# The head of a two-layer graph attention kernel: x loaded first, wq and wk split in column pieces, idle products ahead

## The chip, the cores and the metric

The kernel runs on one core of a Trainium2 chip. The metric is the device time of one execution in microseconds (us). A core has five engines that run beside each other and meet through semaphores: TensorE (PE: matrix products; PEld: its weight loads), VectorE (DVE), ScalarE (ACT), GpSimd (POOL) and SyncE (SP), which here issues all DMAs.

## The reference

x is 128 graphs of 64 nodes with 384 features (8192 tokens); adj says which nodes of a graph are joined. Two layers follow each other, each with a residual and a layer norm:

```
q, k, v = x@Wq+bq, x@Wk+bk, x@Wv+bv              # 6 heads of 64
p   = softmax(q k^T / 8 + (adj ? 0 : -9e15))
x   = layernorm(x + (p v)@Wf + bf)
h   = x@W1 (12 heads of 32);  t = tanh(h)
a   = leaky(t.w_src + (t.w_dst)^T, 0.2), -999 where no edge;  p = softmax(a)
o   = elu(p h + b1);  g = sigmoid(x@H^T + hb)
x   = layernorm(x + g*o + (1-g)*x)
```

## The kernel before, in words

**Tiles and steps.** The tokens go through in 32 tiles of 256 (C = 256, four graphs). The work on a tile is spread over five steps; step T does the first stage of tile T (`on(0)`: q, k, v and scores), the second of tile T-1, and so on to T-4. `steps` (from L249) unrolls the first six steps, runs the middle ones in a loop, and unrolls the end. Each engine runs its own hand-written order of operations inside `step`; they meet by counted semaphores. There is no planner: what is written first on an engine is done first.

**Products in three parts.** f32 products are made of fp32r parts. A matrix M is split in a high half (an activation `Copy` to fp32r) and a low half (M minus the high half, a subtraction on VectorE or GpSimd). `product` (L877 to L879) issues, for each of three blocks of 128 contracted features, hi*hi, hi*lo and lo*hi: nine products. q and k of a tile are made by column piece m = 0, 1, 2 (128 output features each), in banks 1, 0, 1: nine products for q and nine for k each time. Piece 2 uses bank 1 again and waits until ScalarE has copied q and k of piece 0 out (`q_out`, L503, into qT; `k_out`, L509, into kT; these add the biases). v uses banks 0 and 1 and waits for the copies of piece 1, then of piece 2.

**The head.** SyncE issues, in this order: wq, x of tile 0, adj of tile 0, wk, the bias columns (`load_biases`: bq, bk, bv, hb; four small ones of b1; bf broadcast to 128 rows as bf_rep), wf, then wv once one weight is split (it lands where wq did, in space lent by p1T), x, adj and xtok (the tile's tokens by rows) for the next tile, w1 once wk's place (`stage`) is free, hw once wv's is free, and eight small loads of the terms' weights. Each weight is 590 KB, x and xtok of a tile 393 KB.

ScalarE waits for all 15 constants of GpSimd (`CONSTS`), makes one small Exp (`warm`), the high halves of wq and wk (`high_half`, L485), then xh of tile 0 (`x_high`, L497), the high half of wv, waits for all bias loads and for six small results of VectorE (`s_prep`), and enters its steps. In step 0 its order is q_out(0), k_out(0), x_high of tile 1, q_out(1), k_out(1), q_out(2), k_out(2), then the high halves of wf, w1 and hw in this order (`weights_high`), then the copies of v.

VectorE makes the low halves of wq and wk (`low_half`, L667), waits for all bias loads, makes the bv_rep columns and the small bias forms (L859 to L862), tile 0's mask bias (`edge_bias`, L675), then the low halves of wv, wf, w1 and hw, then bias0 = bv@Wf + bf (L867, after TensorE's bias product L901), and only then enters its steps, the first work of which is `scores_out` (L683). GpSimd sets ten constants, selects the diagonal of ident (L382), marks four row groups (L387, L390), and makes xl of tile 0 (`x_low`, L403). TensorE waits for the constants, for both low halves (`s_split` 2) and for xl.

Of the kernel before, what the change touches and what calls it, by code (L numbers as in the profile page):

```python
# [6 lines left out]
def graph_attention_pair(nc, x_tok, x_feat, adj_heads, adj_nodes, wq, bq, wk, bk, wv, bv, wf, bf,  # L7
# [18 lines left out]
    P = 128  # L26
    TOKENS, D = x_tok.shape
    N = adj_nodes.shape[0]
    KT = D // P
# [15 lines left out]
    BIAS_LOADS = 16 * (4 + P // DH1 + 1)  # L45
    BIAS0_READY = 7


# [7 lines left out]
    with ctx:  # L56
# [6 lines left out]
        def sem(name):  # L63
# [58 lines left out]
        warm = sb("warm", [P, 1])  # L122
        stage = sb("stage", [P, KT, D])

# [40 lines left out]
            a1[:, :, :].rearrange("p j t -> p (j t)"), p1T[:, :, :, :, :].rearrange("p g h j n -> p (g h j n)")))  # L165
        stage_1 = stage[:, :, :]
        stages = {"wq": stage_0, "wk": stage_1, "wv": stage_0, "wf": wf_full, "w1": stage_1, "hw": stage_0}
        ORDER = list(stages)

        def head3(b):  # L170
# [97 lines left out]
        def _(sp):  # L268
# [4 lines left out]

            def load_biases():
                for col, b in ((bq_col, bq), (bk_col, bk), (bv_col, bv), (hb_col, hb)):
                    sp.dma_start(col[:, :], b.rearrange("(k p) -> p k", p=P), allow_slow_non_contiguous=True).then_inc(s_bias_load, 16)
                for q in range(HEADS_PER_TILE):
                    sp.dma_start(b1_col[q * DH1:(q + 1) * DH1, :], b1.rearrange("(e o) -> e o", o=1), allow_slow_non_contiguous=True).then_inc(s_bias_load, 16)
                sp.dma_start(bf_rep[:, :], bf.rearrange("(o n) -> o n", o=1).broadcast_to([P, D])).then_inc(s_bias_load, 16)
# [12 lines left out]

            def load(T, par, on, k):
# [4 lines left out]
                sp.dma_start(xt[i][:, :, :], x_feat.rearrange("(k p) t -> p k t", p=P)[:, :, bass.ds(tok, C)]).then_inc(s_x_in[i], 16)  # L298
                wait(sp, s_mask, T, on, k + 2, 1, 1)
                sp.dma_start(adj[i][:, :], adj_heads[:, bass.ds(tok, C)]).then_inc(s_adj_in[i], 16)  # L300
# [31 lines left out]
            def step(T, par, on):  # L332
                if not isinstance(T, int):
                    for k in (-2, -1, 2, 4):
                        sp.compute_val(offset(T, k))
                        for t in range(KT):
                            sp.compute_val(offset(T, k) * 4)
                    for per, n, k in ((1, 1, 0), (1, 1, 1), (2, 2, 4), (1, 1, 4), (1, 1, 2), (2, 2, 3), (16 * KT, 16 * KT, 2)):
                        sp.compute_val(upto(T, k, per, n))
                if on(-2):  # L340
                    load(T, par, on, -2)
                if on(-1):
                    load_tokens(T, par, on, -1)
                if on(2):
                    load_adj1(T, par, on, 2)
                if on(2):
                    exchange(T, par, on, 2)
                if on(4):
                    i, tok = par, offset(T, 4)
                    wait(sp, s_res, T, on, 4, 2, 2)  # L350
                    sp.dma_start(out[bass.ds(tok, C), :].rearrange("(g p) n -> p g n", p=P),
                                 res[i][:, :, :]).then_inc(s_out[i], 16)

            load_weight(0, wq)
# [15 lines left out]
        def _(pool):  # L370
# [291 lines left out]
        def _(dve):  # L662
            def low_half(n):

                hi, lo = W[ORDER[n]]
                dve.wait_ge(s_high, n + 1)
                dve.tensor_tensor(lo[:, :, :], stages[ORDER[n]], hi[:, :, :].bitcast(F32), ALU.subtract).then_inc(s_split, 1)  # L667

# [184 lines left out]

            for n in range(2):
                low_half(n)
# [7 lines left out]
            edge_bias(-1, 1, lambda k: k == -1)  # L863
            for n in range(2, len(ORDER)):
                low_half(n)
# [5 lines left out]
        def _(pe):  # L871
# [32 lines left out]
            def step(T, par, on):  # L904
                prev = 1 - par
                for m in range(KT):
                    if on(0):
                        if not on(1):
                            pe.wait_ge(s_split, 2)
# [7 lines left out]
                        fm = slice(m * P, (m + 1) * P)  # L917
                        b = bank[1 - m % 2]
                        product(b[:, 0:C], weight("wq", fm), tokens(xh[par], xl[par], slice(0, C)))
                        product(b[:, C:2 * C], weight("wk", fm), tokens(xh[par], xl[par], slice(0, C))).then_inc(s_qk, 1)  # L920
                    if on(3) and m == 0:
# [19 lines left out]
                if on(0):  # L941
                    if not on(1):
                        pe.wait_ge(s_split, 3)

# [30 lines left out]
                if on(2):  # L975
                    if not on(3):
                        pe.wait_ge(s_split, len(ORDER))
                        pe.wait_ge(s_terms_load, 16 * 2 * HEADS_PER_TILE)
# [12 lines left out]
                if on(1):  # L991
                    if not on(2):
                        pe.wait_ge(s_split, 4)
                    for g in range(G):
# [26 lines left out]
                if on(3):  # L1021
# [44 lines left out]
```

## Time and profile before

| | |
|---|---|
| Median of 3 runs | 963.6 us (963.29 to 964.33) |
| The profiled execution | 962.95 us, its span 960.2 us |
| PE busy | 879.2 us, 92% of the span |
| DVE, ACT, POOL busy | 728.1, 620.7, 523.4 us |
| Mean granted TensorE clock | 0.968 |
| TensorE's first product | 12.95 us after the span's start |

Times in the profile count from the span's start; the execution is 2.75 us longer than the span. An instruction's row has its start and its duration; instructions of one engine overlap a little, so the distance of two starts is what one costs. A DMA's row in the SyncE queue is its issue; "to landing" is the time from the issue to the last byte's arrival.

### The profile page before, as it was taken

The numbers are of one execution on the slowest core, as the hardware profiler recorded it, in microseconds if no ns is written. First come the engines' busy times: TensorE is split into PE (matmuls) and PEld (weight loads), VectorE is DVE, ScalarE is ACT, GpSimd is POOL, SyncE is SP. The second block draws the span as 40 slices with busy tenths as digits, with TensorE's granted clock in tenths as the row PEclk, the third lists the DMA queues.
The fourth block names the chain that finished last, engine by engine and source line by source line (L and its number), as shares of the span: only waits on it lengthen the run. The fifth ranks groups of instructions, "written<-read, shape, count | busy, mean of one in ns | idle before, by whom it ended". The sixth has DMA issues, their size and how long they took to land. (4 is left out here: it accounts for less than half of the span.)

```text
span 960.2 us, 33474 instructions
## 1 busy us (share of the span) xinstructions
PE 879.2 (92%) x13094; PEld 803.6 (84%) x13094; DVE 728.1 (76%) x1229; ACT 620.7 (65%) x1256; POOL 523.4 (55%) x467
## 2 busy tenths in 40 slices
PE   4899999999999999999999999999999999995541
PEld 4788998989989998989999898998999899995441
DVE  2546877887988788789888887798878878886653
ACT  3445777676667776766677766676777676665442
POOL 4335555566565655665655556656565566554321
PEclk9999999999999999999999999999999999997775
DMA  7201122211111121101111111101111110000000
GB/s 208 87 22 39 42 60 58 58 57 28 32 53 56 56 56 56 55 26 33 53 56 56 56 56 56 33 27 52 56 56 56 56 56 21 25 20 22 24 22 33
DMA packets 51614, 47.40 MB, mean 49 GB/s; under 512 B 18800, under 2 KB 51440, under 8 KB 51568
## 3 DMA queue, kind: packets, MB, share of 16 engines
q1 hardware_dynamic: 51568, 46.76, 16.8%
q8 instruction: 32, 0.52, 0.2%
q14 instruction: 14, 0.11, 0.0%
HBM read 32.58 MB, written 14.16 MB: 49 GB/s over the span
## 5 line engine op out<-in xcount | busy, mean ns | idle before, releaser
L441 POOL TENSOR_TENSOR a<-a,st 128x768 f32<-128x768 f32 x64 | 114.3, 1785 | 209.0 <-DVE st L759 209.0
L781 DVE SCALAR_TENSOR_TENSOR u<-el,b_neg,pair 128x384 f32<-128x384 f32 x64 | 36.4, 611 | 93.3 <-ACT el L598 93.3
L877 PE MATMUL pair<-xh,wq_hi 128*128 128x256 f32 x288 | 88.0, 306 | 20.4 <-POOL xl L403 12.9
L503 ACT ACTIVATE qT<-pair,bq_col 128x256 f32<-128x256 f32 x96 | 45.6, 475 | 71.4 <-PE pair L879 71.4
L877 PE MATMUL pair<-x1h,hw_hi 128*128 128x256 f32 x288 | 83.0, 288 | 0.1
L877 PEld LDWEIGHTS pair<-xh,wq_hi 128*128 128x128 f32 x288 | 54.8, 190 | 31.9 <-issue 30.4
L878 PE MATMUL pair<-xl,wq_hi 128*128 128x256 f32 x288 | 81.2, 282 | 0.0
L879 PE MATMUL pair<-xh,wq_lo 128*128 128x256 f32 x288 | 81.2, 282 | 0.0
L877 PE MATMUL pair<-xh,wk_hi 128*128 128x256 f32 x288 | 81.0, 281 | 0.0
L878 PE MATMUL pair<-xl,wk_hi 128*128 128x256 f32 x288 | 80.8, 280 | 0.0
L879 PE MATMUL pair<-xh,wk_lo 128*128 128x256 f32 x288 | 80.8, 280 | 0.0
L878 PE MATMUL pair<-x1l,hw_hi 128*128 128x256 f32 x288 | 79.8, 277 | 0.0
L879 PE MATMUL pair<-x1h,hw_lo 128*128 128x256 f32 x288 | 79.7, 277 | 0.0
L877 PE MATMUL pair<-w_hi,x1h 128*128 128x384 f32 x192 | 69.8, 364 | 8.4 <-POOL x1l L436 8.4
L562 ACT ACTIVATE terms<-pair 96x256 fp32r<-96x256 f32 x32 | 12.1, 380 | 95.0 <-PE pair L1003 95.0
L877 PE MATMUL pair<-wf_hi,ch 128*128 128x384 f32 x192 | 68.4, 356 | 2.6 <-issue 2.6
L764 DVE TENSOR_REDUCE st<-a 128x12 f32<-128x768 f32 x64 | 60.6, 948 | 13.0 <-ACT a L580 12.9
L446 POOL TENSOR_TENSOR a<-a,st 128x768 f32<-128x768 f32 x32 | 47.2, 1474 | 42.5 <-DVE st L769 42.3
L753 DVE COPY_PREDICATED_SCALAR a<-no_edge,masked_val 128x768 f32 x64 | 69.9, 1092 | 0.1
L414 POOL TENSOR_TENSOR s<-s,st 128x768 f32<-128x768 f32 x32 | 56.4, 1762 | 24.8 <-DVE st L700 24.8
L877 PE MATMUL pair<-wv_hi,xh 128*128 128x384 f32 x192 | 67.7, 353 | 0.0
L878 PE MATMUL pair<-w_lo,x1h 128*128 128x384 f32 x192 | 66.0, 344 | 0.0
(128 smaller groups left out, 3092.6 us busy)
## 6 DMA issues: line engine op xcount, KB each, us to landing
xt<-x_feat SPq DMA_DIRECT2D x32, 384.0 KB, 3.5
xtok<-x_tok SPq DMA_DIRECT2D x32, 384.0 KB, 3.2
out<-res SPq DMA_DIRECT2D x32, 384.0 KB, 2.5
terms_scratch<-terms SPq DMA_DIRECT2D x96, 16.0 KB
adj<-adj_heads SPq DMA_DIRECT2D x32, 32.0 KB, 3.1
adj<-adj_nodes SPq DMA_DIRECT2D x64, 16.0 KB, 2.6
sum_left<-terms_scratch SPq DMA_DIRECT2D x64, 12.0 KB
sum_right<-terms_scratch SPq DMA_DIRECT2D x32, 24.0 KB
```

The source lines that it names most:

```text
L414: pool.tensor_tensor(s0_all(par), s0_all(par), stat0(par, 2), ALU.mult).then_inc(s_p0, 1)
L441: pool.tensor_tensor(a1_part(part), a1_part(part), stat1(0, part), ALU.subtract).then_inc(s_sub1, 1)
L446: pool.tensor_tensor(a1_part(1), a1_part(1), stat1(2, 1), ALU.mult).then_inc(s_p1b, 1)
L503: act.activation(qT[:, m, :], bank[1 - m % 2][:, 0:C], ACT.Identity, bias=bq_col[:, m:m + 1]).then_inc(s_qk_sb, 1)
L562: act.activation(terms[0:96, 0, :], bank[0][0:96, 0:C], ACT.Copy).then_inc(s_terms_hi, 1)
L753: dve.copy_predicated(a1[:, j, :], no_edge[:, :].unsqueeze(1).broadcast_to([P, J1 // 2, C]), masked_val[:, :].unsqueeze(2).broadcast_to([P ...
L764: dve.tensor_reduce(stat1_out(1, part), a1_part(part), AX.X, ALU.add).then_inc(s_sum1, 1)
L781: dve.scalar_tensor_tensor(tokens_of(u, g), tokens_of(el, g), b1_neg1[:, :], six(bank[2 + g]), ALU.add, ALU.max).then_inc(s_u1, 1)
L877: pe.matmul(out_ap, lh, rh, start=(k == 0), stop=False)
L878: pe.matmul(out_ap, lh, rl, start=False, stop=False)
L879: mm = pe.matmul(out_ap, ll, rh, start=False, stop=(k == KT - 1))
```

## The change

- SyncE issues x of tile 0 first, then wq, wk, the columns of bq and bk, wv (now into a second `stage` buffer of its own, so with no wait), adj of tile 0, the columns of bv and hb, b1 and bf, wf, x, adj and xtok of tile 1, then hw (once wq's low half is whole) and w1 (once wk's is). hw is now issued ahead of w1.
- ScalarE waits for two constants in place of fifteen; it makes xh of tile 0 first, then the high halves of wq and wk in three column pieces each, then wv's.
- VectorE makes xl of tile 0 in GpSimd's place, then the low halves of wq and wk in pieces, then wv's, all ahead of the wait for the bias loads.
- TensorE's first tile takes q of pieces 0 and 1, then k of pieces 0 and 1, then q and k of piece 2, each waiting for its own piece of the weight.
- TensorE multiplies ident by itself twelve times as soon as ident is there (a plain f32 product of 128 x 128, into unused columns of bank 7).

```diff
+    WARM_UP = 12
-        stage = sb("stage", [P, KT, D])
+        stage = [sb(f"stage{i}", [P, KT, D]) for i in range(2)]
+        stage_1, stage_2 = stage[0][:, :, :], stage[1][:, :, :]
+        stages = {"wq": stage_0, "wk": stage_1, "wv": stage_2, "wf": wf_full, "w1": stage_1, "hw": stage_0}
+        PIECED = 2
+
+        def halves(n):
+            return KT * min(n, PIECED) + max(n - PIECED, 0)
+
+        def pieces(n):
+            return [slice(m * P, (m + 1) * P) for m in range(KT)] if n < PIECED else [slice(0, D)]
...
+            load_x(*first)
             load_weight(0, wq)
-            load(-2, 0, lambda k: k == -2, -2)
             load_weight(1, wk)
-            load_biases()
+            load_columns((bq_col, bq), (bk_col, bk))
+            load_weight(2, wv)
+            load_adj(*first)
+            load_columns((bv_col, bv), (hb_col, hb))
+            load_rows()
             load_weight(3, wf)
-            load_weight(2, wv, after=1)
-            load(-1, 1, lambda k: k == -2, -2)
+            load_x(*second)
+            load_adj(*second)
             load_tokens(-1, 1, lambda k: k == -1, -1)
-            load_weight(4, w1, after=2)
-            load_weight(5, hw_t, after=3)
+            load_weight(5, hw_t, after=halves(1))
+            load_weight(4, w1, after=halves(2))
...
-            x_low(-1, 1, lambda k: k == -1)
...
-            act.wait_ge(s_const, CONSTS)
+            act.wait_ge(s_const, 2)
-                act.activation(W[ORDER[n]][0][:, :, :], stages[ORDER[n]], ACT.Copy).then_inc(s_high, 1)
+                for cols in pieces(n):
+                    act.activation(W[ORDER[n]][0][:, :, cols], stages[ORDER[n]][:, :, cols], ACT.Copy).then_inc(s_high, 1)
-            for n in range(2):
-                high_half(n)
             x_high(-1, 1, lambda k: k == -1)
-            high_half(2)
+            for n in range(3):
+                high_half(n)
...
-            for n in range(2):
+            dve.wait_ge(s_xh, 1)
+            dve.tensor_tensor(xl[0][:, :, :], xt[0][:, :, :], xh[0][:, :, :].bitcast(F32), ALU.subtract).then_inc(s_xl, 1)
+            for n in range(3):
                 low_half(n)
             dve.wait_ge(s_bias_load, BIAS_LOADS)
...
+                        if on(1) or m == 2:
+                            q_product(m)
+                            k_product(m)
+                        elif m == 0:
+                            q_product(0)
+                            q_product(1)
+                            k_product(0)
+                        else:
+                            k_product(1)
...
+            pe.wait_ge(s_const, MEMSETS + 1)
+            for _ in range(WARM_UP):
+                pe.matmul(bank[7][:, D:D + P], ident[:, :], ident[:, :], start=True, stop=True)
             pe.wait_ge(s_const, CONSTS)
             steps(pe, step)
```

In the first tile `q_product(m)` waits for `s_split` m + 1 and `k_product(m)` for `halves(1) + m + 1`.

## Rows read from the trace of the kernel before

**Rows 1.** Page, part 1: engine, busy us, share of the span, instructions.

```profile
PE 879.2 (92%) x13094; PEld 803.6 (84%) x13094; DVE 728.1 (76%) x1229; ACT 620.7 (65%) x1256; POOL 523.4 (55%) x467
```

**Rows 2.** Windows: stretch, length, busy by engine (PE, PEld, DVE, ACT, POOL), clock, DMA share, GB/s.

```profile
8.00:9.00 1.00, 0.00 (x0) 0.00 (x0) 0.48 (x1) 1.00 (x2) 0.00 (x0) 1.00 0.23 12
10.00:11.00 1.00, 0.00 (x0) 0.00 (x0) 1.00 (x1) 0.27 (x1) 0.65 (x1) 1.00 1.00 141
14.00:15.00 1.00, 1.00 (x6) 1.00 (x6) 0.00 (x0) 0.00 (x0) 0.00 (x0) 1.00 1.06 380
113.00:140.00 27.00, 26.89 (x411) 24.62 (x410) 21.39 (x38) 18.96 (x40) 15.72 (x15) 1.00 0.19 53
```

**Rows 3.** Timeline of TensorE: start, duration, instruction, idle before it and releaser.

```profile
12.95 0.55 PE L877 MATMUL pair<-xh,wq_hi 128*128 128x256 f32 x1 [12.95 <-POOL xl L403]
...
18.63 0.41 PE L879 MATMUL pair<-xh,wq_lo 128*128 128x256 f32 x1
...
18.85 0.31 PE L877 MATMUL pair<-xh,wk_hi 128*128 128x256 f32 x1
...
22.05 0.34 PE L877 MATMUL pair<-wv_hi,xh 128*128 128x384 f32 x1
...
26.19 2.20 PE L901 MATMUL pair<-a,bv_rep 128*128 128x384 f32 x6
...
34.20 0.35 PE L877 MATMUL pair<-xh,wq_hi 128*128 128x256 f32 x1 [1.58 <-ACT kT L509]
```

**Rows 4.** Timeline of VectorE in the head.

```profile
12.47 0.80 DVE L859 TENSOR_SCALAR bv_rep<-ones,bv_col 128x128 f32<-128x128 f32 x3 [1.33 <-DMA bf_rep<-bf]
...
13.39 0.28 DVE L675 TENSOR_SCALAR bias_m<-adj 128x256 f32<-128x256 uint8 x1
...
24.18 1.36 DVE L667 TENSOR_TENSOR wf_lo<-a,wf_hi 128x1152 fp32r<-128x1152 f32 x1 [5.44 <-ACT wf_hi L485]
...
28.43 0.56 DVE L867 TENSOR_TENSOR bias<-pair,bf_rep 128x384 f32<-128x384 f32 x1 [0.35 <-PE pair L901]
28.90 1.01 DVE L683 SCALAR_TENSOR_TENSOR s<-pair,bias_m 128x384 f32<-128x384 f32 x2
```

**Rows 5.** Timeline of ScalarE in the head.

```profile
22.98 1.17 ACT L485 ACTIVATE wf_hi<-a 128x1152 fp32r<-128x1152 f32 x1
...
33.59 0.46 ACT L509 ACTIVATE kT<-pair,bk_col 128x256 f32<-128x256 f32 x1
33.95 0.84 ACT L497 ACTIVATE xh<-xt 128x768 fp32r<-128x768 f32 x1
```

**Rows 6.** Timeline of SyncE's queue: DMA issues in the head.

```profile
7.73 0.42 SPq L279 DMA_DIRECT2D bf_rep<-bf  x1
8.19 0.43 SPq L272 DMA_DIRECT2D a<-wf  x1
9.90 0.37 SPq L272 DMA_DIRECT2D p1T<-wv  x1
10.32 0.49 SPq L298 DMA_DIRECT2D xt<-x_feat  x1
...
12.13 0.47 SPq L272 DMA_DIRECT2D stage<-w  x1
```

**Rows 7.** DMA view, same five issues: size, us from issue to landing.

```profile
bf_rep<-bf SPq DMA_DIRECT2D x1, 192.0 KB, 4.7
...
a<-wf SPq DMA_DIRECT2D x1, 576.0 KB, 5.7
...
p1T<-wv SPq DMA_DIRECT2D x1, 576.0 KB, 6.3
...
xt<-x_feat SPq DMA_DIRECT2D x1, 384.0 KB, 7.0
...
stage<-w SPq DMA_DIRECT2D x1, 576.0 KB, 7.8
```

**Rows 8.** Timeline of GpSimd: ident.

```profile
3.05 0.29 POOL L382 TENSOR_SCALAR_AFFINE_SELECT ident<-ident 128x128 f32<-128x128 f32 x1 [0.25 <-POOL sum_right L380]
```

More of the change, by code:

```diff
@@ L272, in load_weight, with load_columns, load_rows @@
                 sp.dma_start(stages[ORDER[n]], source.rearrange("(k p) n -> p k n", p=P)).then_inc(s_wload[n], 16)
-            def load_biases():
-                for col, b in ((bq_col, bq), (bk_col, bk), (bv_col, bv), (hb_col, hb)):
+            def load_columns(*loads):
+                for col, b in loads:
                     sp.dma_start(col[:, :], b.rearrange("(k p) -> p k", p=P), allow_slow_non_contiguous=True).then_inc(s_bias_load, 16)
+            def load_rows():
                 for q in range(HEADS_PER_TILE):
@@ L291, in offset, with load_x @@
                 return (T - k) * C
-            def load(T, par, on, k):
+            def load_x(T, par, on, k):
                 i = (par + k) % 2
@@ L340, in step @@
                 if on(-2):
-                    load(T, par, on, -2)
+                    load_x(T, par, on, -2)
+                    load_adj(T, par, on, -2)
                 if on(-1):
@@ L352, in step @@
                                  res[i][:, :, :]).then_inc(s_out[i], 16)
+            first, second = (-2, 0, lambda k: k == -2, -2), (-1, 1, lambda k: k == -2, -2)
+            load_x(*first)
             load_weight(0, wq)
-            load(-2, 0, lambda k: k == -2, -2)
             load_weight(1, wk)
-            load_biases()
+            load_columns((bq_col, bq), (bk_col, bk))
[3 more added lines that the diff above has]
+            load_rows()
             load_weight(3, wf)
-            load_weight(2, wv, after=1)
-            load(-1, 1, lambda k: k == -2, -2)
+            load_x(*second)
+            load_adj(*second)
             load_tokens(-1, 1, lambda k: k == -1, -1)
-            load_weight(4, w1, after=2)
-            load_weight(5, hw_t, after=3)
+            load_weight(5, hw_t, after=halves(1))
+            load_weight(4, w1, after=halves(2))
             load_terms()
@@ L665, in low_half @@
                 hi, lo = W[ORDER[n]]
-                dve.wait_ge(s_high, n + 1)
-                dve.tensor_tensor(lo[:, :, :], stages[ORDER[n]], hi[:, :, :].bitcast(F32), ALU.subtract).then_inc(s_split, 1)
+                for i, cols in enumerate(pieces(n)):
+                    dve.wait_ge(s_high, halves(n) + i + 1)
+                    dve.tensor_tensor(lo[:, :, cols], stages[ORDER[n]][:, :, cols], hi[:, :, cols].bitcast(F32), ALU.subtract).then_inc(s_split, 1)
             def edge_bias(T, par, on, k=-1):
@@ L863, in _ @@
             edge_bias(-1, 1, lambda k: k == -1)
-            for n in range(2, len(ORDER)):
+            for n in range(3, len(ORDER)):
                 low_half(n)
@@ L905, in step, with q_product, k_product @@
                 prev = 1 - par
+                def q_product(m):
+                    if not on(1):
+                        pe.wait_ge(s_split, m + 1)
+                    product(bank[1 - m % 2][:, 0:C], weight("wq", slice(m * P, (m + 1) * P)), tokens(xh[par], xl[par], slice(0, C)))
+                def k_product(m):
+                    if not on(1):
+                        pe.wait_ge(s_split, halves(1) + m + 1)
+                    product(bank[1 - m % 2][:, C:2 * C], weight("wk", slice(m * P, (m + 1) * P)),
+                            tokens(xh[par], xl[par], slice(0, C))).then_inc(s_qk, 1)
                 for m in range(KT):
                     if on(0):
-                        if not on(1):
-                            pe.wait_ge(s_split, 2)
                         wait(pe, s_xl, T, on, 0, 1, 1)
@@ L942, in step @@
                     if not on(1):
-                        pe.wait_ge(s_split, 3)
+                        pe.wait_ge(s_split, halves(3))
                     wait_last(pe, T, on, (s_lrelu, 3, 2, 1), (s_s0_sb, 1, 2, 2))
@@ L976, in step @@
                     if not on(3):
-                        pe.wait_ge(s_split, len(ORDER))
+                        pe.wait_ge(s_split, halves(len(ORDER)))
                         pe.wait_ge(s_terms_load, 16 * 2 * HEADS_PER_TILE)
@@ L992, in step @@
                     if not on(2):
-                        pe.wait_ge(s_split, 4)
+                        pe.wait_ge(s_split, halves(4))
                     for g in range(G):
```

9 lines of the change are left out of this document (3 added, 6 removed).

## The prediction

> **What bounds the kernel now.** I read the busy shares first: PE is busy 92% of the span [rows 1], and in the stretch from 113 to 140 us it is busy 26.89 of 27.00 us [rows 2]. A loop that TensorE fills has no slack to win, and the change touches none of it. The chain of waits reaches back only some 22 us from the end, so it says nothing of the start. What is left is the head, read in the timeline engine by engine.
>
> TensorE's first product starts at 12.95 us, released by GpSimd's low half of x [rows 3]. The 27th start after it is at 18.85, so one product takes 5.90/27 = 0.218 us; the next 27 end with v's first product at 22.05, 3.20/27 = 0.118 us each. The product at 18.63 lasts 0.41 us, that at 22.05, of 384 columns instead of 256, only 0.34. The first rate is that of the 1.2 GHz level, the second that of 2.4 GHz, although the granted clock is printed as 1.00 in both; 12.95 us of idleness went before the first. The head of TensorE is thus: idle 12.95, 36 q and k products, 18 more, v at 22.05, scores, the bias product at 26.19, and then tile 1, which stands 1.58 us at 34.20 for ScalarE's kT [rows 3].
>
> What holds that kT? VectorE finishes three low halves of weights, waits a last 0.35 us for the bias product, forms bias0 at 28.43 and takes the first scores out at 28.90 [rows 4]. From there the row maximum, GpSimd's subtraction and ScalarE's exp lead to kT at 33.59 [rows 5] and TensorE at 34.20: 5.30 us of chain. **The time of this scores_out, 28.90, sets the phase of everything behind it**: the steps run on counted waits and nothing in them is tied to an absolute time. So the question is what it becomes.
>
> **Part 1: x first, low half on VectorE, pieces, early ScalarE start.** These take away the wait that started TensorE at 12.95. wq, x and wk are the same bytes as before. VectorE had both their low halves done 1.33 us before bv_rep, at 11.14 [rows 4], and a piece can't be later than that. x's low half costs VectorE 1.36 x 768/1152 = 0.9 us (by wf's low half of 1152 columns [rows 4]) before wq's first piece, while wq is still on its way: the two were loaded one behind the other. Below nothing the cost can't be, above 0.9 neither, and both ends leave k0 (needed at about 10.8) and the rest in time or late by 0.3 us, which part 3 shows to be covered by 2 us. The extra instructions (four halves of each kind in place of two) cost at most some 0.1 us each, off the path.
>
> **Part 2: twelve idle products.** They start when ident is selected, 3.05 + 0.29 = 3.34 us [rows 8]. Each is a plain f32 product of 128 columns. The bias product, three such of 384 columns, takes 2.20 us at the fast rate, so 128 columns take 0.24 us, at half rate 0.49: together 2.9 to 5.9 us, end at 6.2 to 9.2. I take 8.6, near the end of the slow case. If the rise comes 5.9 us after the start, as it did before, it comes at 9.2. Then q0, q1, k0, k1, 36 products at 0.118 plus some 0.3 for those still slow, are over at 8.6 + 4.25 + 0.3 = 13.2. Without any effect of the idle products the rise would be at 14.5 and the 36 products end at 15.5.
>
> **Part 3: what is late next for TensorE.** The third column piece (m=2) waits for q_out(0) and k_out(0), and these two, ScalarE's activations into qT and kT, stand on it behind wv's high half, all bias loads, and s_prep of VectorE. The last bias load is bf_rep: issued 7.73, landed 4.7 later at 12.4, when bv_rep starts [rows 4, 6, 7]; of the eight column loads before it, two now stand ahead of wv and six behind it, the same number ahead of bf_rep. Now wv is issued ahead of it, one issue of 0.5 us, and wv's 590 KB move ahead of it. Before, the DMA engines were nearly idle from 8 to 9 us (share 0.23 [rows 2]), a hole of some 0.75 us that wv now fills. wv needs 590/380 = 1.55 us at the rate of 14 to 15 us [rows 2], so bf_rep is delayed by 1.55 - 0.75 = 0.8; the other bound is its later issue, 0.5. It lands at 12.9 to 13.3; I take 13.2. Preparation takes 13.39 - 12.47 = 0.92 [rows 4], ScalarE's q_out(0) and k_out(0) another 0.36 + 0.46 and TensorE starts 0.15 after that (34.20 against 33.59 + 0.46): m=2 at 15.1. So the 36 products have 2 us to spare, and the idle products are worth nothing for the end by themselves. m=2 takes 18 x 0.118 = 2.1, to 17.2.
>
> v waits for q_out(1) and k_out(1), and those stand behind x_high of tile 1, so behind tile 1's x. It landed at 10.32 + 7.0 = 17.3, 3.4 after wf (8.19 + 5.7 = 13.9), with wv between them landing at 9.90 + 6.3 = 16.2 [rows 6, 7]. wf is now 0.8 later, 14.7, and x follows it at once: 1.1 (the step from wv to x) to 1.5 us later (393 KB at the 256 GB/s of the step from wf to wv, 590/2.3). I take 16.0. xh 0.84, q_out 0.36 and k_out 0.46 [rows 5], TensorE 0.15: v at 17.8, before 22.05, so 4.2 us earlier. bias0 could start 6.38 after v as before (28.43 - 22.05), at 24.2.
>
> **Part 4: what is late next for VectorE.** ScalarE takes wf, w1 and hw in this order, while the SyncE queue now loads hw ahead of w1. w1 lands last. Before, 6.0 us lay between wf at 13.9 and w1 at 12.13 + 7.8 = 19.9, in which wv, x, adj, xtok and w1 moved; now x, adj, xtok, hw and w1, the same bytes. That gives 14.7 + 6.0 = 20.7. Counted from the front instead: hw's 590 KB come on top of what w1 had before it, 1.55 to 2.3 us, and the hole of 0.75 is filled: 20.7 to 21.5. I take 20.9. Then w1's low half starts 1.20 after its high half (24.18 - 22.98 [rows 4, 5]), at 22.15; two low halves at 1.27 apart (from wf_lo at 24.18 to hw_lo's end at 28.08 there are three in 3.90) end at 24.8, bias0 0.47, **scores_out at 25.2**. This is later than the 24.2 + 0.5 of part 3, so the loads decide. Gain 28.90 - 25.2 = **3.7 us**. The wait at 34.20 stays, shifted.
>
> The Trainium skill's page "DMA: Bandwidth & Descriptors", section "Bandwidth", puts the HBM side of a core at about 358 GB/s. By that the 4,980 KB up to w1 would be through in 13.9 us, an estimate from the page, and w1 would not be last; this is the second case below. The trace agrees on single stretches (380 GB/s from 14 to 15 us), not on the mean: up to w1's landing 4,390 KB took 19.9 us from the span's start, 221 GB/s.
>
> **The sum.** The profiled execution took 962.95 us for a span of 960.2; the head's shift gives a span of 956.5 and 959.25. The median is 963.6, 0.65 above the profiled one, so 963.6 - 3.7 = 959.9 us.
>
> **Rivals.** (B) The loads come sooner. At 380 GB/s [rows 2] the 1,999 KB from x to w1 take 5.3 us from wf's 14.7 (w1 at 20.0), and if wf comes with bf_rep's 12.9 instead, w1 at 18.2 and x at 13.9: only the bias barrier of part 3 holds then. m=2 ends at 17.2, v starts there, bias0 at 23.65, scores_out at 24.1: 4.8 us, 958.8. For it: that rate is seen in the queue. Against: bf_rep's slow phase (141 GB/s from 10 to 11 us at a share of 1.00 [rows 2]) is still ahead of x and w1.
>
> (C) TensorE's idle time between k1 (13.2) and m=2 (15.1) lets the clock fall. Then the 18 products of m=2 take 3.9 and v at half rate (0.35 each) runs until 5.9 us after 15.1; v ends some 2.2 us later than in part 3 and bias0 is at 26.2: scores_out 26.7, gain 2.2, 961.4. Against it: 1.58 us of idleness at 34.20 was followed by a product of 0.35 us, not over 0.41. The same time comes if w1 lands at 22.4 (all five transfers behind wf at 256 GB/s, 7.7 us).
>
> (D) The gain does not carry: within a step or two TensorE waits for something that was not shifted, below 0.2%, 962.8. The trace names one absolute thing only, the loads; terms and tile 2's x are now issued earlier, which speaks against.
>
> (E) Slower. The transfers behind bf_rep stay at the slow rate beyond it, because its engines lag: 1,999 KB (x, adj, xtok, hw, w1) at the 141 GB/s of 10 to 11 us take 14.2 us, w1 lands at 28.9, scores_out at 33.2, 4.3 us later than now: 967.9. It decides from the moment that w1 lands after 28.90 - 4.3 = 24.6, 4.7 later than it did. Against it: before, the same queue was back at 380 GB/s by 14 us.
>
> (F) The idle products do nothing: part 2 shows 15.5 against 15.1 for m=2's earliest start; v is still held by x until 17.8. Same time as the forecast, within its range.
>
> **Chances and range.** Forecast with F 0.50 (959.2 to 960.8), B 0.24, C 0.14, D 0.08, E 0.04. The single runs before lie 1.04 us apart, so about 0.2% (1.9 us) is what can be told from no change. The range takes in B with 0.4 us of scatter and C: 958.4 to 961.7. Faster by over 0.2% (below 961.7): forecast, B and most of C, 0.85. Same: the rest of C and D, 0.11. Slower 0.04.
>
> **What would show it.** TensorE's idle products from 3.3 to about 8.6, q0 behind them, m=2 at 15.1 released by ScalarE's kT, v at 17.8, ScalarE's w1_hi waiting for a DMA until 20.9, scores_out at 25.2, and the wait at 34.20 found again near 30.5. Wrong if: the wait before m=2 isn't there (then the bias loads landed sooner, and the gain is above 5); w1_hi doesn't wait (B); the products of m=2 last 0.41 us (C); scores_out is early and the span isn't shorter (D).

## The result, and the profile after

The changed kernel takes 959.01 us (median of 4 runs, 958.25 to 959.13), the kernel before 963.63 (4 runs, 963.29 to 964.33): ratio 0.995, 95% interval 0.9935 to 0.9965, 4.6 us less. Run again later beside eleven runs of the kernel before it gave 959.73 (958.88 to 960.63, 7 runs) against 962.35 (961.02 to 963.64), ratio 0.9973 (0.9962 to 0.9984), 2.6 us less. The kernel is faster; by how much is known only roughly, since the two intervals reach from 1.5 to 6.3 us and overlap near 3.5. Forecast were 959.9 us and a gain of 3.7.

The profiled execution has a span of 957.1 us where it was 960.2, and takes 958.98 us where it took 962.95. TensorE's timeline answers [rows 3] (start, duration, instruction, idle before it and releaser):

```profile
3.40 5.47 PE L1072 MATMUL pair<-ident 128*128 128x128 f32 x24 [3.40 <-POOL ident L402]
8.54 0.45 PE L898 MATMUL pair<-xh,wq_hi 128*128 128x256 f32 x1
...
12.84 0.28 PE L900 MATMUL pair<-xh,wk_lo 128*128 128x256 f32 x1
15.25 0.36 PE L898 MATMUL pair<-xh,wq_hi 128*128 128x256 f32 x1 [2.13 <-issue]
...
15.77 0.42 PE L898 MATMUL pair<-xh,wq_hi 128*128 128x256 f32 x1
...
18.97 0.34 PE L898 MATMUL pair<-wv_hi,xh 128*128 128x384 f32 x1
...
23.07 2.20 PE L922 MATMUL pair<-a,bv_rep 128*128 128x384 f32 x6
...
31.09 0.36 PE L898 MATMUL pair<-xh,wq_hi 128*128 128x256 f32 x1 [1.58 <-ACT kT L526]
...
43.26 0.52 PE L898 MATMUL pair<-wf_hi,ch 128*128 128x384 f32 x1
```

The idle products begin at 3.40 and the first real one at 8.54; the 36 of the first two pieces are issued at the fast rate by 12.84. Then TensorE stands for 2.13 us, and the third piece, from 15.56 on, goes at 0.41 us a product: half the clock. v starts at 18.97, the bias product at 23.07, the known wait of 1.58 us is at 31.09 where it was at 34.20. At 43.26 products of 384 columns take 0.52 us, which are 0.34 otherwise: a second fall. The windows show both (stretch, length, busy by engine, clock, DMA share, GB/s):

```profile
15.00:18.00 3.00, 2.75 (x14) 2.78 (x15) 0.00 (x0) 1.72 (x4) 0.70 (x1) 0.59 1.08 381
18.00:21.00 3.00, 3.00 (x18) 3.00 (x18) 0.00 (x0) 1.82 (x4) 1.12 (x1) 0.84 1.17 281
42.00:45.00 3.00, 3.00 (x14) 3.00 (x13) 1.12 (x2) 0.85 (x1) 0.41 (x1) 0.64 0.09 16
45.00:48.00 3.00, 2.26 (x13) 1.78 (x12) 1.62 (x3) 0.00 (x0) 0.00 (x0) 0.79 0.00 0
```

The number to read is the clock, third from the end: 0.59 and 0.84, then 0.64 and 0.79, where the kernel before has no stretch under 1.00 between 12 us and its last 90 us.

VectorE after, which answers [rows 4]:

```profile
6.53 1.82 DVE L686 TENSOR_TENSOR wq_lo<-p1T,wq_hi 128x384 fp32r<-128x384 f32 x1 [0.32 <-ACT wq_hi L505]
...
13.35 0.68 DVE L880 TENSOR_SCALAR bv_rep<-ones,bv_col 128x128 f32<-128x128 f32 x3 [0.48 <-DMA bf_rep<-bf]
...
21.10 1.36 DVE L686 TENSOR_TENSOR wf_lo<-a,wf_hi 128x1152 fp32r<-128x1152 f32 x1 [6.68 <-ACT wf_hi L505]
...
25.31 0.56 DVE L888 TENSOR_TENSOR bias<-pair,bf_rep 128x384 f32<-128x384 f32 x1 [0.31 <-PE pair L922]
25.78 1.01 DVE L702 SCALAR_TENSOR_TENSOR s<-pair,bias_m 128x384 f32<-128x384 f32 x2
```

ScalarE after, which answers [rows 5]:

```profile
16.38 0.84 ACT L514 ACTIVATE xh<-xt 128x768 fp32r<-128x768 f32 x1 [1.23 <-DMA xt<-x_feat]
...
19.91 1.16 ACT L505 ACTIVATE wf_hi<-a 128x1152 fp32r<-128x1152 f32 x1
20.96 1.17 ACT L505 ACTIVATE w_hi<-stage 128x1152 fp32r<-128x1152 f32 x1
```

The issues of bf_rep and of w1 in SyncE's queue [rows 6]:

```profile
8.93 0.42 SPq L289 DMA_DIRECT2D bf_rep<-bf  x1
...
12.02 0.90 SPq L280 DMA_DIRECT2D stage<-w  x1
```

And the median us from issue to landing, the last number of the view of the DMAs [rows 7]:

```profile
bf_rep<-bf SPq DMA_DIRECT2D x1, 192.0 KB, 4.4
...
stage<-w SPq DMA_DIRECT2D x1, 576.0 KB, 8.9
```

scores_out stands at 25.78, 3.12 us earlier than the 28.90 of [rows 4]. How that shift goes on, taken from the start of the first `y` of each tile (VectorE, L732; before L713), is the book-keeping of the whole case:

| | 1st tile | 2nd | 3rd | 4th | 30th | last of 32 | span |
|---|---|---|---|---|---|---|---|
| before, us | 46.39 | 67.39 | 94.13 | 121.27 | 832.94 | 889.72 | 960.2 |
| after, us | 43.50 | 65.80 | 91.80 | 118.94 | 830.26 | 886.72 | 957.1 |
| shift | 2.89 | 1.59 | 2.33 | 2.33 | 2.68 | 3.00 | 3.1 |

The second fall costs 1.5 us. Its place is the product with wf of tile 0 (L877 before, L898 after), which starts 3.11 us earlier than before:

```profile
44.53 0.42 PE L877 MATMUL pair<-wf_hi,ch 128*128 128x384 f32 x1 [2.57 <-issue]
```

```profile
41.42 0.41 PE L898 MATMUL pair<-wf_hi,ch 128*128 128x384 f32 x1 [2.57 <-issue]
```

At the second tile's `y` 1.59 are left. (The first tile's `y` at 43.50 already lies 0.2 us into the loss.) 0.7 come back between the second and the third tile, mostly because the kernel before waited there for a DMA, 0.8 us by this line of its table of waits, which the changed kernel's lacks:

```profile
PEld pair L927 <- DMA sum_left<-terms_scratch: 0.8, 1, 0.8
```

Behind the 30th tile the profile of the kernel before is a slow one: all twelve profiles of the experiments gain 0.65 to 1.47 us on it from there to the last `y`, e11 most, whose shift had been -0.23 until then; the changed kernel's gains 0.32. So about 1 us of a comparison of two spans can come from this end.

Of the 3.97 us between the two profiled executions 0.87 lie outside the span (2.75 and 1.88 us). In the eleven later runs of the kernel before, this remainder was 1.74 to 1.94 in seven and 2.48 to 2.72 in four; in the seven of the changed kernel it was 1.78 to 1.95. So part of the first figure, 4.6, may be where those four runs of the kernel before fell; of the four it is known for the profiled one alone. Over all runs on record the longer remainder (2.27 to 3.09 us) is found in 51 of 76 runs of the three kernels without idle products (the kernel before, e1, e11), and in none of 68 runs of the ten that have some, where it is at most 1.96. Why it has two values isn't known, and that the idle products remove the longer one isn't shown: no run was made for it.

### The profile page after: what moved, and what is told of

It is laid out like the page before. It is cut to its first block and busy times, and to the rows that moved or that the text cites. A ratio compares the mean times of both kernels' runs of the same rounds, so it can differ in the third digit from the quotient of the medians.

```text
span 957.1 us, 33530 instructions
## 1 busy us (share of the span) xinstructions
PE 883.9 (92%) x13118; PEld 808.1 (84%) x13118; DVE 731.2 (76%) x1234; ACT 621.9 (65%) x1260; POOL 522.3 (55%) x466
## 5 line engine op out<-in xcount | busy, mean ns | idle before, releaser
L898 PE MATMUL pair<-xh,wq_hi 128*128 128x256 f32 x288 | 87.6, 304 | 9.8 <-issue 6.6
L898 PE MATMUL pair<-x1h,hw_hi 128*128 128x256 f32 x288 | 83.0, 288 | 0.1
L898 PE MATMUL pair<-xh,wk_hi 128*128 128x256 f32 x288 | 81.0, 281 | 0.0
L898 PE MATMUL pair<-w_hi,x1h 128*128 128x384 f32 x192 | 69.6, 363 | 8.4 <-POOL x1l L456 8.4
L898 PEld LDWEIGHTS pair<-xh,wq_hi 128*128 128x128 f32 x288 | 54.4, 189 | 21.5 <-issue 20.0
L898 PE MATMUL pair<-wf_hi,ch 128*128 128x384 f32 x192 | 69.1, 360 | 2.6 <-issue 2.6
L898 PE MATMUL pair<-wv_hi,xh 128*128 128x384 f32 x192 | 67.7, 352 | 0.0
L900 PE MATMUL pair<-w_hi,x1l 128*128 128x384 f32 x192 | 65.8, 343 | 0.0
```

The lines of the kernel that those rows point to most:

```text
L898: pe.matmul(out_ap, lh, rh, start=(k == 0), stop=False)
L900: mm = pe.matmul(out_ap, ll, rh, start=False, stop=(k == KT - 1))
```

## Experiments

**Theory A.** TensorE's start is no longer on the path. The third piece is held by ScalarE's barrier (all bias loads, VectorE's small results), v by that piece or tile 1's x, and scores_out by wf, w1 and hw through ScalarE and VectorE; besides, TensorE's new idle stretches cost clock. **Rival B.** TensorE's start and rate, or the loads alone, carry the gain.

### e1_no_idle and e2_fill_first: what the idle products are worth

```diff
-    WARM_UP = 12
+    WARM_UP = 0                    # e1
...
                         else:
                             k_product(1)
+                            for _ in range(9):     # e2
+                                pe.matmul(bank[7][:, D:D + P], ident[:, :], ident[:, :], start=True, stop=True)
```

> The changed kernel without the twelve idle products. Theory A (they buy nothing at the end, because the third piece waits for ScalarE's q and k, and these for the bias loads, until 15.25 us): the 36 first products start at about 7.3 us at 0.21 us each, so that they end at or before 15.2; with no idle stretch ahead of the third piece its 18 products are fast, v starts near 18.1 and not 18.97, scores_out about 0.6 us earlier than in the changed kernel (25.78): 958.2 to 959.1 us. Rival B (the idle products give the fast clock 2.75 us earlier, as in the sum of products at either level): third piece only after 16.2, and still slow in part; 960.5 to 962 us.

> The changed kernel with nine more idle products in the stretch from 13.0 to 15.25 us in which TensorE stood before the third piece. Theory A (the idle stretch cost the clock): granted clock 1.00 from 15 to 19 us, third piece done at 17.4, v at about 18.1, released by ScalarE's kT; w1, which landed at 20.9, is then the last for VectorE, scores_out at 25.2 instead of 25.78: 0.6 us less than the changed kernel, 958.4 us, and 1.3 more (957.1) if the second fall at 42.8 us goes too. Rival B (the fall comes from something else, such as all loads at 380 GB/s at that time): clock 0.50 from 16 to 18 us as before, 959.0 us.

e1 took 959.37 us (958.61 to 961.42, 5 runs; ratio 0.9969, 0.9952 to 0.9985), e2 958.79 (957.87 to 959.64, 4 runs; 0.9954, 0.9937 to 0.997). TensorE in e1, then ScalarE's wait and VectorE's scores_out there:

```profile
8.82 0.41 PE L899 MATMUL pair<-xl,wq_hi 128*128 128x256 f32 x1
...
15.99 0.35 PE L898 MATMUL pair<-xh,wq_hi 128*128 128x256 f32 x1 [0.67 <-issue]
...
19.00 0.41 PE L898 MATMUL pair<-wv_hi,xh 128*128 128x384 f32 x1 [0.66 <-ACT kT L526]
...
21.79 1.16 ACT L505 ACTIVATE w_hi<-stage 128x1152 fp32r<-128x1152 f32 x1 [1.14 <-DMA stage<-w]
...
26.00 1.01 DVE L702 SCALAR_TENSOR_TENSOR s<-pair,bias_m 128x384 f32<-128x384 f32 x2
```

Without idle products the first products take 0.41 us until 13.5, and yet TensorE is ready before the third piece and waits 0.67 us for it: some 24 products at half rate and 12 at the fast one fit ahead of it. The third piece is then fast, and w1's landing, 1.14 us after ScalarE was ready for it, sets scores_out at 26.00, 0.2 from the changed kernel. Rival B's 960.5 to 962 didn't come as a median (one run of five took 961.42), and 959.37 lies 0.3 above A's range. The idle products are worth nothing that shows in the span (medians 957.6 us here, 957.8 in e12 below). Outside it three of e1's five runs have 2.50 to 2.62 us, where no run of the changed kernel has over 1.95; with so few runs it can't be said whether that is worth anything in the time.

e2 was meant to bridge the idle stretch and didn't: in that execution bf_rep landed at 14.83, and TensorE still stood before the third piece, this time behind the added products.

```profile
12.64 2.17 PE L957 MATMUL pair<-ident 128*128 128x128 f32 x18
...
16.73 0.36 PE L898 MATMUL pair<-xh,wq_hi 128*128 128x256 f32 x1 [1.92 <-issue]
...
17.28 0.42 PE L899 MATMUL pair<-xl,wq_hi 128*128 128x256 f32 x1
```

The clock fell at 17.3 again. bf_rep's landing, read from bv_rep's start in the thirteen profiles that have the new order of loads, lies between 13.35 and 14.83: the changed kernel's own profile has the earliest. The run is inconclusive on what a full bridge gives.

### e3_fill_both and e4_fill_w1: bridging the wait before wf's product, and w1 ahead of hw

```diff
                     if not on(2):
                         pe.wait_ge(s_split, halves(4))
+                        pe.wait_ge(s_v_sb, 3)
+                        for _ in range(11):
+                            pe.matmul(bank[0][:, 0:P], ident[:, :], ident[:, :], start=True, stop=True)
...
-            load_weight(5, hw_t, after=halves(1))      # e4
             load_weight(4, w1, after=halves(2))
+            load_weight(5, hw_t, after=halves(1))
```

Both also have e2's nine products.

> As the last, and eleven idle products in tile 0's wait before its wf product (38.85 to 41.42 us in the changed kernel). Theory A: no fall at 42.8 us, so the shift of 3.1 us that the changed kernel has at 31 us is still there at 70 us (it has 1.59 there): 957.1 us or less. Rival B (the 1.3 us that were lost between 43 and 46 us come back by themselves, since the later steps wait for other things): 958.4 us.

> As the last, with w1 loaded ahead of hw, in the order in which ScalarE takes them. Theory A (with the third piece fast, w1's landing at 20.9 decides when the first scores leave; swapped, w1 lands at 19.1 and hw at 20.9): hw_lo ends at 23.5, scores_out waits for the bias product only, 24.9: another 0.3 us, 956.8 us. Rival B (loads decide nothing, TensorE does): no difference to the last, within 0.2 us.

e3 took 961.58 us (959.12 to 962.56, 10 runs; ratio 0.9981, 0.9971 to 0.9992), e4 961.21 (958.61 to 963.11, 10 runs; 0.9985, 0.9975 to 0.9994): both are slower than the changed kernel by 1.5 to 1.9 us of e12's median, and neither theory had said so. Their profiles show the ends of their scatter: e3's is its slowest run (962.56), e4's its fastest (958.61). The bridge itself worked, in both the clock stays at 1.00 from 36 to 48 us, and e4 has a shift of 3.79 us at the first tile and 4.78 at the fourth, against 2.89 and 2.33. In e3 the clock fell elsewhere, behind the wait before tile 1's third piece, which was 1.80 us:

```profile
30.69 0.39 PE L898 MATMUL pair<-xh,wq_hi 128*128 128x256 f32 x1 [1.80 <-ACT kT L526]
...
31.52 0.41 PE L899 MATMUL pair<-xl,wq_hi 128*128 128x256 f32 x1
```

Of the 3.51 us by which that piece is earlier than before, 1.98 are left at the first `y`. And both lose late. The waits of e3 between 800 and 820 us, and TensorE's row in e4:

```profile
PE pair L900 <- issue: 1.4, 1, 1.4
```

```profile
812.12 0.39 PE L900 MATMUL pair<-xh,wk_lo 128*128 128x256 f32 x1 [1.25 <-issue]
```

TensorE stands for 1.4 and 1.25 us without a releaser that the profile shows, in the middle of a product; e4's shift goes from 4.48 to 2.98 over that tile, e3's, where the clock fell once more behind the stall (0.66 from 815 to 818 us), from 2.95 to -0.14. The changed kernel (12 idle products), e2 (21) and e10 below (11) have no such wait there, e3 and e4 (32) do. That TensorE's instructions come late because there are more of them was only argued; and since e4's fastest run has the stall too, the profiles don't show what makes its median 961.21.

On the order of w1 and hw e4 says this: hw_lo ended 0.82 us before TensorE's bias product and scores_out came at 25.08, against 25.39 in e3, where ScalarE waited 1.21 us for w1. The 0.3 us is what A gave; it is within the scatter of the landings, and in the time nothing shows (961.21 against 961.58).

### e5_barrier_x, e6_scores_first, e8_both_w1: the barrier and VectorE's queue

```diff
-            act.wait_ge(s_bias_load, BIAS_LOADS)              # e5: before ScalarE's steps
-            act.wait_ge(s_prep, BIAS0_READY - 1)
+            act.wait_ge(s_qk_bias, 32)                        # bq and bk alone
...
-                x_high(T, par, on)
+                if on(1):
+                    x_high(T, par, on)
                 q_out(T, par, on, 1)
...
+                if not on(1):
+                    x_high(T, par, on)                        # the barrier now stands in weights_high
                 weights_high(T, par, on)
```

```diff
                 edge_bias(T, par, on)                         # e6: VectorE's step
+                if on(0) and not on(1):
+                    low_half(3)
+                    dve.wait_ge(s_prep_mm, 1)
+                    dve.tensor_tensor(bias0[:, :], bank[7][:, 0:D], bf_rep[:, :], ALU.add).then_inc(s_prep, 1)
...
                 recip0(T, par, on)
+                if on(0) and not on(1):
+                    low_half(4)
+                    low_half(5)
...
-            for n in range(3, len(ORDER)):
-                low_half(n)
-            dve.wait_ge(s_prep_mm, 1)
-            dve.tensor_tensor(bias0[:, :], bank[7][:, 0:D], bf_rep[:, :], ALU.add).then_inc(s_prep, 1)
             steps(dve, step)
```

e8 is both, with w1 ahead of hw.

> The changed kernel in which ScalarE waits only for the bq and bk columns before its first step (the wait for all bias loads and VectorE's small results moves ahead of wf's high half) and takes tile 1's xh after the six q and k copies of tile 0. Theory A (TensorE's third piece is held by the bias barrier and v by tile 1's x, and behind both w1's landing near 20.9 decides for VectorE): third piece at 13.1, v at 15.3, TensorE's bias product over at 21.7, but w1_hi waits for its load and scores_out comes at about 25.2 (25.78 in the changed kernel), TensorE idle some 5 us before tile 1's third piece, with a risk of a slow clock behind it: 958.4 to 959.7 us. Rival B (TensorE's own start decides): scores_out at 22.2, 3.5 us less, 955.4 us.

> The changed kernel in which VectorE takes tile 0's scores, maximum and mask ahead of wf's low half and bias0, and the low halves of w1 and hw only after tile 0's reciprocal. Theory A (VectorE's queue of three low halves and bias0 ahead of the first scores is what sets the phase, as the prediction says): scores_out at 23.2 in place of 25.78, tile 1's third piece at 28.5 in place of 31.09: 956.3 us. Rival B (ScalarE's high halves and TensorE's v hold the same chain anyway): at most 0.5 us, 958.5 us.

> Both of the last two together, and w1 loaded ahead of hw. Theory A: v at 15.3, scores_out at 19.5, ScalarE's exp of tile 0 behind hw_hi and the copies of v (hw landing at 20.9) at 23.8, tile 1's third piece near 24.7 against 31.09: 952.6 us, if nothing behind gives it back; 954 us if the clock falls once more in one of the stretches in which TensorE now waits. Rival B (the steps behind wait for something that is not shifted, such as tile 1's or tile 2's loads): no better than the better of the last two.

e5 took 958.62 us (958.21 to 960.01, 5 runs; ratio 0.996, 0.9946 to 0.9974). Its TensorE and VectorE:

```profile
19.67 2.20 PE L927 MATMUL pair<-a,bv_rep 128*128 128x384 f32 x6
...
24.99 0.35 PE L903 MATMUL pair<-xh,wq_hi 128*128 128x256 f32 x1 [3.11 <-ACT v L533]
...
23.07 1.36 DVE L691 TENSOR_TENSOR w_lo<-stage,w_hi 128x1152 fp32r<-128x1152 f32 x1 [2.21 <-ACT w_hi L506]
...
26.08 1.01 DVE L707 SCALAR_TENSOR_TENSOR s<-pair,bias_m 128x384 f32<-128x384 f32 x2
```

TensorE is 3.4 us earlier with its bias product (19.67 against 23.07) and the time of the first scores is no better, 26.08: they wait for w1 as A said, and TensorE waits 3.11 us for v's copies behind the high halves, and 1.4 us after that wait's end the clock falls (0.89 and 0.54 from 24 to 30 us). This settles it against rival B: of 3.4 us at TensorE nothing reached scores_out. Nor did the 3.11 us and that fall cost anything, since the next wait took them in.

e6 took 958.46 us (957.1 to 959.41, 4 runs; 0.9953, 0.9936 to 0.9969), e8 957.46 (957.28 to 958.05, 4 runs; 0.9947, 0.9931 to 0.9964). VectorE in e6 and then in e8:

```profile
22.66 1.02 DVE L702 SCALAR_TENSOR_TENSOR s<-pair,bias_m 128x384 f32<-128x384 f32 x2 [7.88 <-PE pair L996]
...
24.78 2.65 DVE L686 TENSOR_TENSOR wf_lo<-a,wf_hi 128x1152 fp32r<-128x1152 f32 x1
```

```profile
19.57 1.02 DVE L707 SCALAR_TENSOR_TENSOR s<-pair,bias_m 128x384 f32<-128x384 f32 x2 [4.71 <-PE pair L1001]
...
39.46 0.52 PE L906 MATMUL pair<-wf_hi,ch 128*128 128x384 f32 x1
```

scores_out came at 22.66 and 19.57 (A: 23.2 and 19.5), so VectorE's queue was what held it; but the time was over A's in both, 2.2 and 4.9 us. The forecasts of the third piece of tile 1 left out what the moved low halves do: wf_lo takes 2.65 us beside GpSimd's subtraction where it took 1.36, and in e6 GpSimd's multiplication takes 2.46 where it took 1.48. And both lose 1.5 us at wf's product: in e8 it starts at 38.32, 6.21 us earlier than before, and the shift is 4.66 at the second tile.

### e9_late_act, e7_no_pieces, e11_loads_only: which part carries the gain

```diff
-            act.wait_ge(s_const, 2)
+            act.wait_ge(s_const, CONSTS)              # e9
...
-        PIECED = 2
+        PIECED = 0                                    # e7; TensorE waits for s_split 1 (q) and 2 (k)
```

e11 is the kernel before with the SyncE lines and the second `stage` buffer of the change, and nothing else of it.

> The changed kernel with ScalarE waiting for all fifteen constants again (7.9 us) before its first work. Theory A (everything before the bias barrier has 2 us to spare): xh at 8.0 instead of 4.4, q's first piece at about 10.6 instead of 8.5, k's second done at 14.9, third piece at 15.2 as before and now without an idle stretch ahead of it, so fast: 958.4 to 959.1 us. Rival B (x first and the early start carry the gain): 2.1 us more, 961.1 us.

> The changed kernel with wq and wk split whole, not in column pieces. Theory A (all before the bias barrier has slack): q's first product about 1 us later than 8.5, third piece still near 15.3 behind ScalarE's q and k copies, scores_out as in the changed kernel within the loads' scatter of 0.7 us: 958.5 to 959.8 us. Rival B (pieces carry part of the gain): 1 us or more slower, over 960 us.

> The kernel before with nothing but the change's order of loads and wv's buffer of its own; ScalarE, VectorE, GpSimd and TensorE as before (ScalarE waits for fifteen constants, wq and wk whole and ahead of xh, GpSimd's low half of x, no idle products). Theory A (the gain needs both TensorE's earlier start and the earlier loads): first product near 12.95, v near 22, scores_out 28.3 to 28.9: 962.3 to 963 us. Rival B (the loads alone carry it): scores_out near 26, 959.5 us.

e9 took 959.77 us (958.22 to 961.49, 9 runs; ratio 0.9968, 0.9958 to 0.9979), e7 960.18 (958.73 to 960.76, 7 runs; 0.9968, 0.9957 to 0.998), e11 962.38 (961.64 to 963.68, 10 runs; 0.9999, 0.999 to 1.0009). TensorE and VectorE's scores_out in e9, VectorE in e7, VectorE in e11:

```profile
9.78 0.55 PE L898 MATMUL pair<-xh,wq_hi 128*128 128x256 f32 x1 [2.04 <-DVE wq_lo L686]
...
15.90 0.36 PE L898 MATMUL pair<-xh,wq_hi 128*128 128x256 f32 x1
...
18.84 0.41 PE L898 MATMUL pair<-wv_hi,xh 128*128 128x384 f32 x1 [0.59 <-ACT kT L526]
...
25.85 1.01 DVE L702 SCALAR_TENSOR_TENSOR s<-pair,bias_m 128x384 f32<-128x384 f32 x2
```

```profile
25.65 1.01 DVE L702 SCALAR_TENSOR_TENSOR s<-pair,bias_m 128x384 f32<-128x384 f32 x2
```

```profile
27.59 1.01 DVE L695 SCALAR_TENSOR_TENSOR s<-pair,bias_m 128x384 f32<-128x384 f32 x2
```

In e9 the first product is 1.2 us later, part of the 36 run at half rate, v starts at 18.84 (18.97 in the changed kernel). Its scores_out is at 25.85, and in e7 at 25.65 (25.78). Neither the early start of ScalarE nor the pieces moves the point that sets the phase. Both times lie above A's ranges, by 0.7 and 0.4 us, and e7's 960.18 is in the range that B had (over 960); beside e12's 959.73 it is 0.45 us, inside the scatter of both, so that nothing shows that the pieces are worth anything, nor that they aren't worth half a microsecond. In e11 the loads alone bring scores_out to 27.59, 1.3 us earlier than before, outside A's 28.3: TensorE's clock rose at 15.9, 3 us after its first product and not 5.9; then the second fall takes it back (0.71 and 0.72 from 42 to 48 us), and of the time nothing is left. So the loads alone aren't enough; with them, TensorE may start up to 1.2 us later than it does (e9). That the new order of loads is needed is argued from the waits alone: no run has the rest of the change with the old order, so this rival stands untested. Nor is it shown why e11 stays at 962.38 in its median: e12 below has the same head in its profile (scores_out at 27.61) and differs from e11's by the second fall.

### e12_same: the changed kernel as a yardstick

> The changed kernel itself, unaltered, as the yardstick for the other experiments, whose kernel before ran at 962.8 us and not at 963.6. Theory A (the loads' landing and the place of the clock's falls differ from execution to execution, and pieces and the early ScalarE start carry nothing): a wider spread than the 958.25 to 959.13 seen so far, reaching over 960, with a median of 959.3 to 960.2, beside e7_no_pieces (960.18) and e9_late_act (959.77); bf_rep's landing between 13.3 and 14.8 us, scores_out between 25.4 and 26.1. Rival B (pieces and early start are worth about 1 us): all runs below 959.3 again, median 958.9. Time outside the span 1.8 to 2.0 us in both cases.

959.73 us (958.88 to 960.63), in A's range and over B's, and with it e7 and e9 are at most 0.5 us slower. The time outside the span, said to be 1.8 to 2.0 us for both kernels, was that for the changed one alone. In its profile

```profile
15.93 0.55 PE L898 MATMUL pair<-xh,wq_hi 128*128 128x256 f32 x1 [2.89 <-issue]
...
27.14 0.56 DVE L888 TENSOR_TENSOR bias<-pair,bf_rep 128x384 f32<-128x384 f32 x1 [1.18 <-PE pair L922]
27.61 1.01 DVE L702 SCALAR_TENSOR_TENSOR s<-pair,bias_m 128x384 f32<-128x384 f32 x2
```

bf_rep landed 0.7 us later than in the first profile, the idle stretch was 2.89 us, all of the third piece and the first six products of v were slow, and scores_out came at 27.61, 1.5 us over the range that A gave. It had no second fall (2.57 us of waiting before wf's product notwithstanding), and its span was 958.5. One kernel, two profiles, 1.8 us apart in the head: that is the size of the scatter in which all these runs must be read.

### e10_fill_wf: the version that follows

e8 with `WARM_UP = 0` and e3's eleven products before wf's product of tile 0.

> The kernel of e8_both_w1 without the twelve idle products ahead, and with eleven idle products in tile 0's wait before its wf product. Theory A (that wait costs the clock in the changed kernel, in e6 and in e8, each time some 1.3 us; and the stall of 1.3 us near 812 us, seen only in the two kernels with 20 and more added products, comes with their number): no granted clock below 1.00 from 36 to 46 us, no such stall, 1.3 us less than e8_both_w1: 956.2 us. Rival B (any added product in step 1 brings the stall back, or the clock falls elsewhere instead): 957.5 us or more.

954.42 us (953.69 to 955.74, 4 runs), ratio 0.991 (0.9893 to 0.9926): 8.4 us less than the kernel before beside it, and the fastest of all; A had said 956.2. TensorE and a window of it:

```profile
36.25 2.72 PE L1039 MATMUL pair<-ident 128*128 128x128 f32 x22
38.84 0.44 PE L906 MATMUL pair<-wf_hi,ch 128*128 128x384 f32 x1
```

```profile
39.00:42.00 3.00, 3.00 (x18) 2.95 (x18) 1.58 (x2) 0.84 (x1) 0.88 (x1) 1.00 0.05 11
```

No second fall, no late stall: the shift is 5.66 us at the first tile and 5.65 at the second, 6.39 at the fourth, 6.56 at the thirtieth. Its span is 1.6 us shorter than e8's, near A's 1.3 and the 1.5 that the fall costs; the medians differ by 3.0, more than the profiles explain.

## Why the prediction was right, point by point

The time, 959.9 forecast, is 0.9 and 0.2 us above the two medians of 959.01 and 959.73. The path was right; one term was mis-sized, another was missing, and part of the closeness is luck. Its steps:

- **The point that sets the phase** [rows 4]: right. TensorE's wait moved with it from 34.20 to 31.09, and e5 and e9, which change TensorE's and ScalarE's start by 1 to 3 us, leave both scores_out and the time where they were, and e6, e8 and e10, which move it, shift all that follows.
- **Part 1**: in time, as said, but a piece's low half was forecast without GpSimd beside it. It took 1.82 us, to 8.35, so that the first product couldn't come much before 8.5: where the idle products were over sooner (8.05 in e2), TensorE waited 0.43 us for it. There were 2 us to spare; e7 and e9 show that.
- **Part 2**: right in both. Idle products to 8.6 (8.5), worth nothing for the span (e1). "5.9 us after the start" was no constant: 5.1 in the changed kernel, 3 in e11.
- **Part 3, bias barrier**: bf_rep at 13.2 (13.3), third piece at 15.1 (15.25), x at 16.0 (16.4). **The step that failed is the price of the third piece**, 2.1 us. It was priced at the fast clock and took 3.7 (15.25 to 18.97), the idle stretch of 2.13 us ahead of it having cost the clock. v came 1.2 us late, 18.97 for 17.8: 0.3 of it for tile 1's x, whose copies ended at 17.95, and 0.9 for the third piece. e9 and e12 show what the idle stretch costs: bf_rep landed alike in both (bv_rep at 14.00 and 14.03), e9 had no idle stretch ahead of the third piece and let the scores leave at 25.85, e12 had 2.89 us of it and 27.61. In e12, then, the head gains only 1.3 us, less than C's 2.2. What that costs in the time isn't shown, since the medians of the two runs are alike (959.77 and 959.73). This was rival C's mechanism, to which I had given 0.14: TensorE's idleness was weighed against one wait of 1.58 us alone. In the first profile its price was lower than C's, because the clock rose at 18.9 and not 5.9 us after 15.1.
- **Part 4**: w1 landed at 12.02 + 8.9 = 20.9, as forecast, and yet wasn't the last: the late third piece, whose q and k copies stand ahead of wf_hi on ScalarE, delayed wf_hi to 19.91, so w1_hi followed at 20.96 without a wait, and bias0 waited 0.31 us for TensorE. scores_out 25.78 for 25.2, gain 3.1 for 3.7. In e1, e3, e5, e7 and e9, where TensorE was in time, ScalarE did wait for w1, by 1.1 to 3.1 us.
- **The shift carries** (the opposite was rival D): missed a term, the second fall, 1.5 us in the profiled execution. What brought the sum back to the forecast was nothing that it had in it: 0.7 us of a DMA wait that this execution of the kernel before had, 0.8 spread over the rest of the run, and 0.87 outside the span. With a head gain of 3.1 less 1.5 alone the figure would have been near 962.0. That the forecast is this near is luck in that part.
- **B, E and F**: the loads weren't sooner, nor later (B, E); F holds for the span, as the forecast said it would without a change of the time.
- The page "DMA: Bandwidth & Descriptors" of the Trainium skill, section "Bandwidth", gives some 358 GB/s; by it the bytes up to w1 would have been through at 13.9 us (an estimate from the page). w1 landed at 20.9, so the measurement decides: 4,980 KB in 20.9 us are 238 GB/s, near the 221 of the kernel before. Single stretches go above the page's figure, as the 381 GB/s from 15 to 18 us.

## What to carry to other kernels

Find the point in the head that sets the phase of the loop, and count back from it through every engine's queue: a faster first product was worth nothing here, while the barrier, VectorE's queue behind it and the filled wait were together worth another 5 us (e10's 954.4 against 959.7; e10 has w1 ahead of hw and no idle products at the start, too). Where an edit makes TensorE faster ahead of a wait, the wait grows and the clock behind it can fall; price the work behind a new idle stretch at either clock. Before believing a difference of 1 us in one profile, look at the same rows in a second profile of the same kernel.

## What the runs showed of the hardware

- **The same wait costs the clock or doesn't.** Before wf's product of tile 0 TensorE stands 2.57 us in eleven of the fourteen profiles. In five (the changed kernel, e6, e7, e8, e11) products at 0.52 us follow, and between the start of that product and the second tile's `y` 1.5 us of the shift are lost in each of them; in six (before, e1, e2, e5, e9, e12) neither is so. In the three in which the wait was filled (e3, e4, e10), no slow product follows. Elsewhere in the head waits of 1.92 us (e2), 2.04 (e9, ahead of its first product), 2.13 and 2.89 (both profiles of the changed kernel) were followed by half rate within 0.6 us, waits of 2.00, 2.33 and 2.56 us (e7, e8, e6) were not, and 3.11 us (e5) only 1.4 us later. Before tile 1's third piece a wait of 1.80 us was followed by half rate (e3), those of 1.57 to 1.75 us in nine other profiles weren't. Duration alone doesn't decide it.
- **VectorE and GpSimd slow each other.** A low half of 384 columns takes 0.55 us alone and 1.82 beside GpSimd's select, one of 1152 columns 1.36 alone and 2.65 beside GpSimd's subtraction; GpSimd's select of sum_left took 1.03 us where it took 0.29 before, beside VectorE's xl. The Trainium skill's page "GPSIMD Engine Reference", section "Specifications", says that GpSimd shares its SBUF interfaces with VectorE and contends there with VectorE's instructions that have two SBUF inputs; these are such, and the trace agrees.
- **One broadcast load's landing scatters by 1.5 us** (bf_rep, 13.35 to 14.83 us) from execution to execution, which is as large as most effects looked for here.
- **Open**: why the time outside the span has two values in the kernels without idle products and one in those with them, and whether the stall of 1.3 us near 812 us comes from the number of TensorE's instructions.
